# Expert rows weighted and added to the residual in DRAM, and a result copied from DRAM in single rows

## The chip, the cores and the metric

One core of a Trainium2 chip. The time is in device microseconds (us) for one execution of the whole program. A time with its profile comes from one profiled execution, whose span runs from the first instruction to the last.

## What is computed

A batch of 8 images and texts is embedded and concatenated to 8 x 192 tokens of width 192; a hybrid block (windowed softmax attention, a linear attention, an MLP) and an attention layer follow, and then a mixture of 8 experts with top-2 routing. Only the last matters here:

```python
logits = (x @ w_g).reshape(N, E)                       # N = 1536 tokens, E = 8
router_probs = softmax(where(sel, logits, NEG_INF))    # over the two chosen experts
exp_mask = exp_mask * (exp_rank < cap)                 # cap = 480 rows an expert
xb = einsum('nec,nd->ecd', sec_mask, xf)               # rows sent to each expert
h = gelu(einsum('ecd,edf->ecf', xb, fc_w) + fc_b)
out = einsum('ecf,efd->ecd', h, pj_w) + pj_b
y = einsum('nec,ecd->nd', cb_weight, out)              # weighted sum of at most two rows
```

The result is the residual `x` plus `y`, as `[8, 192, 192]` in float32.

## The kernel before

The tokens are worked on as four pairs of sequences, two pairs at a time: streams X and Y run interleaved by a string written out by hand (`WOVEN`), in two halves (`u` = 0, 1). A pair is three tiles of 128 tokens: one of image tokens of both sequences, and one of text tokens for each. At the end of a half, `choose` picks each token's two experts from its logits, TensorE counts ranks, and `find_slots` turns them into slot numbers (`sidx`). `choose(0)` stands on VectorE (DVE) at the end of the first half; `find_slots(0)` comes some steps into the second, in `a_xT`; `choose(1)` and `find_slots(1)` come when both streams are done. GpSimd (POOL) then scatters the normalized token rows to the experts' slots in DRAM (`xb_rows`, L1342). A row has 193 numbers; the last is the token's home: its second choice goes to row `2n + 2` of `home_rows`, its first to `2n + 1`, and between the two scatters DVE subtracts 1 from that number (`first_ids`, L1183). Slots that nobody takes stay zero, and their home is one of 960 spare rows.

The residual plus the rows' sums is kept in SBUF as `hx_all` (L1334, `f_ln2`). SP fills the slots of `xb_rows` and all 3072 rows of `home_rows` with zeros at the start (L428, L430), ahead of the second half's tokens.

The experts run in turn, two (`j` = 0, 1) for each `u` of a loop of four. For each, SP loads weights (`expert_in`) and the 4 x 120 rows (`rows_in`, L451); TensorE (PE) turns the rows (L502), multiplies to the hidden layer (`first_product`) and back (`second_product`), 120 slots at a time, into two banks in turn. DVE adds the bias from PSUM (L1257) and raises `ob`; PE waits for `ob` before it uses a bank again. POOL scatters each tile of 120 rows to `home_rows` (`rows_home`, L1389). PE works on the next expert meanwhile.

When all scatters have landed, SP gathers `home_rows` in four transfers of 576 KB (L471), one for a pair. DVE multiplies each row by its weight `wgt` and adds: two operations for each of 12 tiles, 24 in all (L1274), the first of a tile with `hx_all`. SP stores each pair in three transfers (L475, L477). The weights are worked out on DVE after `find_slots(1)` (L1229 to L1238), from one exponential on ScalarE (ACT, L929).

Of the kernel before, what the change touches and what calls it, by code (L numbers as in the profile page):

```python
# [29 lines left out]
P = 128  # L30
D = 192
# [24 lines left out]
ROW = D + 1  # L56
HOME = 1 + 2 * TOKENS
# [32 lines left out]
def build(nc, d, out):  # L90
    ctx = ExitStack()
    with ctx:
# [157 lines left out]
        FILL_X, FILL_Y = 10, 8  # L250
        fill_x, fill_y = EXPERTS * CAP * ROW // P // FILL_X, 2 * TOKENS * D // P // FILL_Y
        zrow = hx_all[:, PAIRS // 2:PAIRS, :, :].rearrange("p a t d -> p (a t d)")
        assert max(fill_x, fill_y) <= PAIRS // 2 * TILES * D
        ZFILL = 16 * (FILL_X + FILL_Y)
        R = Named()
        NT = PAIRS * TILES
        for name, shape, dt in (("m", [P, 2, NT], F32), ("eq", [P, NT, EXPERTS], F32),
# [10 lines left out]
                                ("wgt", [P, PAIRS, TILES, 2], F32),  # L268
# [20 lines left out]
        g_rows = [(X, Y)[p // 2].work[:, (p % 2) * TILES * 2 * D:(p % 2 + 1) * TILES * 2 * D]  # L289
                  .rearrange("p (t k n) -> p t k n", t=TILES, k=2) for p in range(PAIRS)]  # L290
        y_out = cut(X.g_work, 0, NT, D)
# [6 lines left out]
        for j in range(2):  # L298
            for s, per in (("fc_in", 112), ("pj_in", 16), ("xb_in", 16), ("xbT_ps", 2), ("xbT", 2),
                           ("bp_in", 16), ("fc_ps", 6), ("he", 6), ("pj_ps", 4), ("ob", 4), ("home", 3), ("carried", SLOT_TILES), ("st", 16 * SLOT_TILES)):  # L300
# [3 lines left out]
        gat = [sem(f"gathered{j}") for j in range(PAIRS)]  # L304
        sem("ymid")
        sem("yout")
# [43 lines left out]
        def _(sp):  # L350
# [75 lines left out]
            zy = home_dram[1:HOME, :].rearrange("(k p r) n -> k p (r n)", p=P, k=FILL_Y)  # L426
# [30 lines left out]
            expert_in(0, 1)  # L457
            for j in range(3):
# [8 lines left out]
            homes = home_dram[1:HOME, :].rearrange("(a t p k) d -> a p t k d", a=PAIRS, t=TILES, p=P)  # L467
# [4 lines left out]
            for p in range(PAIRS):  # L472
                sp.wait_ge(SEM["yout"], TILES * p + 1)
                for b in range(2):
# [1019 lines left out]
```

## Time and profile before

| | us |
|---|---|
| median of 3 runs | 680.06 |
| range of these | 677.39 to 683.76 |
| the profiled execution's own time | 680.68 |
| its span | 678.5 |
| PE busy | 557.8 (82%) |
| DVE busy | 321.5 (47%) |
| DMA engines, mean rate over the span | 53 GB/s |

The profile gives busy time by engine, groups of instructions by line, the chain of work that ended last, and windows of time. A line such as `L485` or `L108` is a helper's and belongs to many callers; the names of the tiles tell them apart. `work_y` holds the experts' rows and results, `w_m` and `w_tok` the experts' weights, since the buffers are used again.

### The profile page before, as it was taken

The page shows a single profiled execution, that of the slowest core. Times are in us where ns is not written, and L with a number is a line of the kernel's source. Part 1 is how long each engine was busy: PE and PEld are TensorE (multiplying, and loading weights), DVE is VectorE, ACT ScalarE, POOL GpSimd, SP SyncE. Part 2 cuts the span into 40 slices and gives each one's busy share as a digit, 9 for nine tenths or more (in the row PEclk, how much of TensorE's full clock was granted, in tenths as well). Part 3 has the DMA queues.
Part 4 walks back from the last instruction along what each step waited for, and adds up shares of the span by engine and source line. Part 5 has one row for each costly group of instructions (what it writes and reads, how often), then busy time and mean ns, then how long its engine had stood idle before and what let it go on. Part 6 is the DMA issues. An engine that isn't in the chain of part 4 may idle for free.

```text
span 678.5 us, 11538 instructions
## 1 busy us (share of the span) xinstructions
PE 557.8 (82%) x4782; PEld 361.7 (53%) x4782; DVE 321.5 (47%) x849; ACT 178.5 (26%) x283; POOL 118.4 (17%) x181
## 2 busy tenths in 40 slices
PE   4797988899998778889888899888603999999990
PEld 3554545566754466545455567545501666666650
DVE  1567559455467645774787464745530111111104
ACT  1423421022332412234220323224100322222220
POOL 5100000032100121300012231000342222222230
PEclk9799967589999987999887999969755999999995
DMA  9870000000000000100000004100012244444306
GB/s 244 213 281 2 1 2 1 1 1 0 1 1 2 4 22 1 36 2 1 2 19 18 1 0 110 44 2 2 0 42 74 51 120 119 120 119 119 85 23 214
DMA packets 38985, 35.63 MB, mean 53 GB/s; under 512 B 12465, under 2 KB 33175, under 8 KB 38938
## 3 DMA queue, kind: packets, MB, share of 16 engines
q1 hardware_dynamic: 36250, 29.63, 15.8%
q0 software_dynamic: 2688, 5.33, 2.6%
q8 instruction: 36, 0.59, 0.4%
q14 instruction: 11, 0.09, 0.0%
HBM read 23.11 MB, written 11.82 MB: 51 GB/s over the span
## 4 chain that ended last, share of the span: by engine, by line
PE 65%; DVE 21%; POOL 4%; ACT 4%; issue 4%; DMA 2%; POOLq 0%; DVEq 0%; ACTq 0%; SPq 0%
PE ps_y L485 32%; PE ps_x L485 29%; DVE negm_x L1015 3%; DVE negm_y L1015 1%; PE ps_x L502 1%; DVE xhat_y L993 1%; DVE xhat_x L993 1%; DVE work_y L1072 1%; DVE g_work_x L1274 1%; DVE negm_x L1013 1%; DVE work_x L1072 1%; POOL xb_rows L1342 1%; DVE st_y L979 1%; POOL rs_y L1313 1%; PE ps_y L496 1%
## 5 line engine op out<-in xcount | busy, mean ns | idle before, releaser
L1257 DVE TENSOR_TENSOR work_y<-ps_y,b_pj 120x192 f32<-120x192 f32 x32 | 11.5, 358 | 125.9 <-PE ps_y L485 125.9
L1311 POOL TENSOR_TENSOR ve_x<-mv_x,eps 128x3 f32<-128x3 f32 x14 | 2.7, 192 | 256.8 <-DVE mv_x L983 256.8
L485 PE MATMUL ps_y<-work_y 16*128 16x128 f32 (+4 forms) x864 | 39.4, 343 | 4.3 <-ACT OT_y L820 2.7
L485 PE MATMUL ps_x<-work_x 16*128 16x128 f32 (+4 forms) x864 | 38.2, 337 | 2.1 <-ACT OT_x L820 1.3
L1342 POOL DMA_INDIRECT xb_rows<-xh_all,r_sidx x24 | 23.4, 977 | 93.1 <-DVE xh_all L1183 66.4
L947 ACT ACTIVATE work_x<-ps_x,b_fc 128x480 f32<-128x480 f32 x32 | 19.4, 657 | 75.5 <-PE ps_x L485 75.5
L485 PEld LDWEIGHTS ps_y<-work_y 16*128 16x128 f32 (+3 forms) x864 | 26.4, 180 | 22.1 <-issue 15.3
L485 PEld LDWEIGHTS ps_x<-work_x 16*128 16x128 f32 (+3 forms) x864 | 25.5, 175 | 19.3 <-issue 17.0
L1389 POOL DMA_INDIRECT home_rows<-work_y,home x32 | 32.0, 1001 | 7.6 <-issue 7.6
L485 PE MATMUL ps_y<-w_tok,work_x 128*120 128x192 f32 x192 | 32.0, 327 | 0.0
L485 PE MATMUL ps_y<-w_m,work_x 128*120 128x192 f32 x192 | 31.9, 326 | 0.0
L485 PEld LDWEIGHTS ps_y<-w_tok,work_x 128*120 128x120 f32 x192 | 31.0, 183 | 0.7 <-issue 0.7
L485 PEld LDWEIGHTS ps_y<-w_m,work_x 128*120 128x120 f32 x192 | 31.1, 183 | 0.0
L502 PE MATMUL ps_x<-identf,work_y 120*128 120x120 f32 x64 | 9.1, 291 | 24.5 <-DMA work_y<-xb_rows 24.5
L485 PE MATMUL ps_x<-g_work_y,w_fc 128*128 128x480 f32 (+1 forms) x64 | 25.3, 657 | 1.3 <-ACT g_work_y L905 1.3
L1035 DVE STREAM_TRANSPOSE rec_x<-OT_x 128x384 f32<-128x384 f32 x18 | 10.3, 574 | 29.7 <-ACT OT_x L820 29.7
L1387 POOL TENSOR_TENSOR pool_carrier<-eps 128x1 f32<-128x1 f32 x32 | 5.9, 183 | 103.1 <-DVE work_y L1257 102.7
L874 ACT ACTIVATE work_x<-ps_x 128x1792 f32<-128x1792 f32 x8 | 13.3, 1663 | 38.9 <-PE ps_x L485 38.9
L502 PEld LDWEIGHTS ps_x<-identf,work_y 120*128 120x128 f32 x64 | 7.2, 151 | 29.5 <-issue 29.5
L485 PE MATMUL ps_x<-g_work_y,w_m 128*128 128x480 f32 (+1 forms) x64 | 22.6, 597 | 0.0
L820 ACT ACTIVATE OT_y<-ps_y 128x384 f32<-128x384 f32 x18 | 8.8, 490 | 51.1 <-PE ps_y L485 51.1
L1015 DVE TENSOR_REDUCE negm_y<-ps_y 128x8 f32<-128x1536 f32 x12 | 21.0, 1750 | 0.0
(288 smaller groups left out, 1115.7 us busy)
## 6 DMA issues: line engine op xcount, KB each, us to landing
xb_rows<-hx_all SPq DMA_DIRECT2D x10, 289.5 KB, 6.1
work_y<-xb_rows SPq DMA_DIRECT2D x8, 361.9 KB, 5.7
home_rows<-hx_all SPq DMA_DIRECT2D x8, 288.0 KB, 5.7
w_m<-e_pj_dram SPq DMA_DIRECT2D x4, 576.0 KB, 4.1
w_tok<-e_pj_dram SPq DMA_DIRECT2D x4, 576.0 KB, 4.2
w_fc<-e_fc_dram SPq DMA_DIRECT2D x8, 144.0 KB
w_m<-e_fc_dram SPq DMA_DIRECT2D x8, 144.0 KB, 2.3
work_x<-home_rows SPq DMA_DIRECT2D x2, 576.0 KB, 4.4
```

Of the source, the lines that this page charges most:

```text
L485: return pe.matmul(out_, lhsT, rhs, start=start, stop=stop, skip_group_check=skip)
L502: return [pe.transpose(ps[:, s, at], rows[:, s * P // 2:s * P // 2 + P], identf[0:n, 0:n]) for s in range(2)]
L820: return act.activation(dst, src, ACT.Copy)
L874: act.activation(c.PT[g % 2][:], c.ps[:, :, 0:W_FULL], ACT.Exp).then_inc(SEM[f"{c.n}_P"], 1)
L947: act.activation(heT[:, m, :], ps[:, 0:CAP], ACT.Gelu, bias=b_fc[j][:, m:m + 1]).then_inc(SEM[n + "he"], 1)
L993: dve.tensor_scalar(c.norms[name].dst(t), c.norms[name].src(t), c.mv[:, t, 0:1], c.rs[:, t:t + 1], ALU.subtract, ALU.mult).then_inc(SEM[f" ...
L1015: dve.tensor_reduce(c.negm[:, 1:3, :, HD + g].rearrange("p t h -> p h t"), c.ps[:, :, P:W_Q].rearrange("p h (t k) -> p h t k", t=2), AX, A ...
L1035: dve.transpose(c.rec[:], o).then_inc(SEM[f"{n}_div"], 1)
L1072: dve.tensor_tensor(c.PT[g % 2][:], c.ps[:, :, 0:W_FULL], keep01[:].unsqueeze(1).to_broadcast([P, GH, W_FULL]), ALU.mult)\
L1257: dve.tensor_tensor(ob[j][:, t, :], Y.ps[0:SLOTS, 2 + t % 2, 0:D], b_pj[j][0:SLOTS, :], ALU.add)\
L1342: pool.indirect_dma_start(out=xb_dram, out_offset=bass.IndirectOffsetOnAxis(ap=R.sidx[:, p, t, k:k + 1], axis=0), in_=xh_all[:, p, t, :], ...
L1389: pool.indirect_dma_start(out=home_dram, out_offset=bass.IndirectOffsetOnAxis(ap=home[j][:, t:t + 1], axis=0), in_=ob[j][:, t, :], in_offs ...
```

## The change

The expert's result is weighted in the expert stage, and its scatter adds it to the residual in DRAM. For this a row of `xb_rows` gets one number more (194), the token's weight for that expert; both of a token's choices now have the same home, row `n + 1`, and `home_rows` has half as many rows.

- The eight zero fills of `home_rows` go. SP stores `hx_all` there instead, in four transfers, after the first two experts' weights are loaded.
- The exponential is taken per half on ACT (`second_odds`), in the first half ahead of a stream's `h0` copy. On DVE the subtraction for it moves into `choose`, ahead of the copy `fb`. `second_weights(u)` writes the second choice's weight into the rows after `find_slots(u)`, and POOL's scatters of second choices wait for it. `first_weights` copies in the first choice's weight where `first_ids` subtracted 1.
- The late ranks and the weights `wgt` go.
- DVE scales each tile after its bias; PE waits for the bias alone (`biased`), POOL and SP for the scale (`ob`). `rows_in` waits for `ob` as well.
- POOL scatters with `compute_op=ALU.add`. Before an expert's first scatter it waits for all four of the expert before.
- The gathers, the 24 operations and the 12 stores at the end go. `copy_out` copies from `home_rows` to the result, DRAM to DRAM: SP the even rows of each sequence, ACT the odd ones, four transfers each. By splitting even from odd, every row of 768 bytes is a piece of its own.

```diff
-ROW = D + 1
-HOME = 1 + 2 * TOKENS
+ROW = D + 2
+HOME = 1 + TOKENS
...
+        def copy_out(eng, odd):
+            sums = home_dram[1:HOME, :].rearrange("(a t b s two) d -> two t b a s d", a=PAIRS, t=TILES, b=2, two=2)
+            texts = home_dram[1:HOME, :].rearrange("(a t s two) d -> two t a s d", a=PAIRS, t=TILES, two=2)
+            rows = out.rearrange("(a b) (s two) d -> two b a s d", b=2, two=2)
+            for b in range(2):
+                eng.dma_start(rows[odd, b, :, 0:IMG // 2, :], sums[odd, 0, b]).then_inc(SEM["ystored"], 16)
+                eng.dma_start(rows[odd, b, :, IMG // 2:SEQ // 2, :], texts[odd, 1 + b]).then_inc(SEM["ystored"], 16)
...
-            for k in range(FILL_Y):
-                sp.dma_start(zy[k], zrow[:, 0:fill_y]).then_inc(SEM["zfill"], 16)
...
             def rows_in(u, j):
                 need_last(sp, f"e{j}_xbT_ps", u)
+                need_last(sp, f"e{j}_ob", u)
...
+            sums = home_dram[1:HOME, :].rearrange("(a t p) d -> a p t d", a=PAIRS, t=TILES)
+            for c in (X, Y):
+                need(sp, f"{c.n}_hx", TURNS - 1)
+            for p in range(PAIRS):
+                sp.dma_start(sums[p], hx_all[:, p, :, :]).then_inc(SEM["summed"], 16)
...
-            for p in range(PAIRS):
-                sp.dma_start(g_rows[p], homes[p]).then_inc(gat[p], 16)
...
+            copy_out(sp, 0)
+            sp.wait_ge(SEM["ystored"], 16 * 8)
...
                 if j == 1:
-                    need(pe, "e0_ob", u)
+                    need(pe, "e0_biased", u)
...
+            def second_odds(u):
+                act.wait_ge(SEM["dm"], u + 1)
+                n = slice(AT_ONCE * u, AT_ONCE * (u + 1))
+                act.activation(R.ex[:, n], R.dm[:, n], ACT.Exp).then_inc(SEM["exp_d"], 1)
...
             def a_h0(c, u, g):
+                if u == 1 and not first_to(c, ("f", "logit", 0)):
+                    second_odds(0)
...
+            for j in range(2):
+                need(act, f"e{j}_st", EXPERTS // 2 - 1)
+            copy_out(act, 1)
...
+                dve.tensor_tensor(R.dm[:, n], R.m[:, 1, n], R.m[:, 0, n], ALU.subtract).then_inc(SEM["dm"], 1)
                 dve.tensor_copy(R.fb[:].rearrange("p a t k e -> p (a t) k e")[:, n], R.first[:, n, :, :])\
                    .then_inc(SEM["fbcast"], 1)
...
+            def second_weights(u):
+                n = slice(AT_ONCE * u, AT_ONCE * (u + 1))
+                dve.wait_ge(SEM["exp_d"], u + 1)
+                link(dve.tensor_scalar(R.den[:, n], R.ex[:, n], 1.0, None, ALU.add))
+                link(dve.reciprocal(R.p[:, 0, n], R.den[:, n]))
+                dve.tensor_tensor(weights[:, STREAMS * u:STREAMS * (u + 1), :],
+                                  R.ex[:, n].rearrange("p (a t) -> p a t", t=TILES),
+                                  R.p[:, 0, n].rearrange("p (a t) -> p a t", t=TILES), ALU.mult).then_inc(SEM["ids"], 1)
...
                     dve.tensor_tensor(ob[j][:, t, :], Y.ps[0:SLOTS, 2 + t % 2, 0:D], b_pj[j][0:SLOTS, :], ALU.add)\
+                       .then_inc(SEM[n + "biased"], 1)
+                    need(dve, n + "biased", u, t + 1)
+                    dve.tensor_scalar(ob[j][:, t, :], ob[j][:, t, :], xb[j][:, t, D + 1:D + 2], None, ALU.mult)\
                        .then_inc(SEM[n + "ob"], 1)
...
             def rows_home(u, j):
+                if j == 1:
+                    need(pool, "e0_st", u)
+                else:
+                    need_last(pool, "e1_st", u)
...
-                                            in_=ob[j][:, t, :], in_offset=None).then_inc(SEM[f"e{j}_st"], 16)
+                                            in_=ob[j][:, t, :], in_offset=None, compute_op=ALU.add).then_inc(SEM[f"e{j}_st"], 16)
+
+            pool.wait_ge(SEM["summed"], 16 * PAIRS)
```

## Rows read from the trace of the kernel before

**Rows 1.** The page, parts 1 and 2: PE's busy share, and its busy tenths by slice.
```profile
PE 557.8 (82%) x4782; PEld 361.7 (53%) x4782; DVE 321.5 (47%) x849; ACT 178.5 (26%) x283; POOL 118.4 (17%) x181
...
PE   4797988899998778889888899888603999999990
```

**Rows 2.** Chain of waits, 655 to 679 us: start us, length us, what.
```profile
660.96 2.51 DMA home_rows<-work_y,home
...
663.53 3.84 DMA work_x<-home_rows
...
667.40 7.33 DVE g_work_x L1274 x22
```

**Rows 3.** Timeline of the tail: start us, us, engine, line, operation, out<-in, idle before.
```profile
660.14 0.36 DVE L1257 TENSOR_TENSOR work_y<-ps_y,b_pj 120x192 f32<-120x192 f32 x1 [1.59 <-PE ps_y L485]
...
660.96 1.00 POOL L1389 DMA_INDIRECT home_rows<-work_y,home  x1 [0.18 <-issue]
...
675.91 0.59 SPq L477 DMA_DIRECT2D out_dram<-g_work_x  x1
```

**Rows 4.** DMA issues: out<-in, queue, count, KB each, median us from issue to landing.
```profile
home_rows<-hx_all SPq DMA_DIRECT2D x8, 288.0 KB, 5.7
...
out_dram<-g_work_x SPq DMA_DIRECT2D x8, 48.0 KB, 2.0
```

**Rows 5.** Windows again, ahead of the routing scatters and among the zero fills.
```profile
480.00:500.00 20.00, 7.76 (x47) 6.99 (x46) 10.36 (x47) 2.75 (x5) 5.04 (x7) 0.58 0.00 0
...
28.00:34.00 6.00, 5.79 (x46) 3.77 (x45) 3.20 (x11) 2.46 (x5) 0.55 (x1) 1.00 1.09 343
...
40.00:46.00 6.00, 5.66 (x43) 3.08 (x42) 4.17 (x8) 0.98 (x2) 0.00 (x0) 1.00 1.05 402
```

**Rows 6.** Timeline of the second half's routing, DVE and POOL.
```profile
493.57 0.16 DVE L1224 TENSOR_TENSOR r_dm<-r_m 128x12 f32<-128x12 f32 x1
...
497.42 0.17 DVE L1178 CAST r_sidx<-r_dumpv 128x12 int32<-128x12 f32 x1
...
498.22 0.17 DVE L1234 TENSOR_SCALAR r_den<-r_ex 128x12 f32<-128x12 f32 x1
498.41 1.06 POOL L1342 DMA_INDIRECT xb_rows<-xh_all,r_sidx  x1 [13.28 <-DVE r_sidx L1178]
...
498.69 0.17 DVE L1236 TENSOR_TENSOR r_p<-r_ex,r_p 128x12 f32<-128x12 f32 x1
```

**Rows 7.** Timeline at the turnover between the halves, ACT and DVE.
```profile
259.03 0.33 ACT L820 ACTIVATE h_y<-ps_y 128x192 f32<-128x192 f32 x1 [7.29 <-PE ps_y L485]
...
275.59 0.17 DVE L1178 CAST r_sidx<-r_dumpv 128x12 int32<-128x12 f32 x1
275.68 0.69 DVE L1013 TENSOR_REDUCE negm_x<-ps_x 128x4 f32<-128x512 f32 x1
```

**Rows 8.** Groups by line and form: busy us, mean ns of one, idle before.
```profile
L993 DVE TENSOR_SCALAR xhat_x<-xln_x,mv_x,rs_x 128x192 f32<-128x192 f32 x12 | 3.8, 376 | 5.0 <-POOL rs_x L1313 5.0
```

**Rows 9.** Expert stage: timeline, a window, and landings at L451 and L1389.
```profile
610.70 1.00 POOL L1389 DMA_INDIRECT home_rows<-work_y,home  x1 [0.18 <-issue]
611.08 0.36 SPq L451 DMA_DIRECT2D work_y<-xb_rows  x1
...
618.02 1.04 PE L502 MATMUL ps_x<-identf,work_y 120*128 120x120 f32 x8
...
622.36 1.00 POOL L1389 DMA_INDIRECT home_rows<-work_y,home  x1 [0.52 <-issue]
...
612.00:614.00 2.00, 2.00 (x8) 0.68 (x4) 0.00 (x0) 1.21 (x2) 0.00 (x0) 1.00 0.67 231
...
DMA to landing us min/median/max: 3.8/5.7/5.8
...
DMA to landing us min/median/max: 2.5/2.5/6.2
```

**Rows 10.** Windows of 2 us in the tail: busy by engine, PEclk, DMA share, GB/s.
```profile
666.00:668.00 2.00, 0.00 (x0) 0.00 (x0) 0.60 (x2) 0.00 (x0) 0.00 (x0) 0.50 1.05 395
```

More of the change, by code:

```diff
@@ L303, in build @@
         AT_ONCE = STREAMS * TILES
-        gat = [sem(f"gathered{j}") for j in range(PAIRS)]
-        sem("ymid")
-        sem("yout")
+        sem("summed")
         sem("ystored")
@@ L786, in second_product @@
                 if j == 1:
-                    need(pe, "e0_ob", u)
+                    need(pe, "e0_biased", u)
                 else:
-                    need_last(pe, "e1_ob", u)
+                    need_last(pe, "e1_biased", u)
                 for t in range(SLOT_TILES):
                     if t >= 2:
-                        need(pe, n + "ob", u, t - 1)
+                        need(pe, n + "biased", u, t - 1)
                     for m in range(MT):
@@ L927, in _ @@
             })
-            act.wait_ge(SEM["dm"], 1)
-            act.activation(R.ex[:], R.dm[:], ACT.Exp).then_inc(SEM["exp_d"], 1)
+            second_odds(1)
             def scaled_rows(u, j):
@@ L1113, in _ @@
             lg = logits[:].rearrange("p a t e -> p (a t) e")
-            ids = xh_all[:, :, :, D]
+            ids, weights = (xh_all[:, :, :, n] for n in (D, D + 1))
             desc_b = desc[:].unsqueeze(1).to_broadcast([P, AT_ONCE, EXPERTS])
@@ L1178, in find_slots, with first_weights @@
                 dve.tensor_copy(sidx, dumpv).then_inc(SEM["slots"], 1)
-            def first_ids(j, pairs):
+            def second_weights(u):
[6 more added lines that the diff above has]
+                                  R.p[:, 0, n].rearrange("p (a t) -> p a t", t=TILES), ALU.mult).then_inc(SEM["ids"], 1)
+            def first_weights(j, pairs):
                 dve.wait_ge(scat[j], 16 * (AT_ONCE if j == 0 else TILES))
-                dve.tensor_scalar(ids[:, pairs, :], ids[:, pairs, :], -1.0, None, ALU.add).then_inc(SEM["ids"], 1)
+                dve.tensor_copy(weights[:, pairs, :], R.p[:, 0, :].rearrange("p (a t) -> p a t", t=TILES)[:, pairs])\
+                   .then_inc(SEM["ids"], 1)
             def a_xT(c, u, g):
@@ L1187, in a_xT @@
                     find_slots(0, c.ps)
+                    second_weights(0)
             def f_logit(c, u, g):
@@ L1194, in f_logit @@
                     dve.wait_ge(SEM["ld_route"], LOADED["route"])
-                    dve.tensor_scalar(ids, home_id[:], 1.0, None, ALU.add).then_inc(SEM["ids"], 1)
+                    dve.tensor_scalar(ids, home_id[:], 0.5, 0.5, ALU.mult, ALU.add).then_inc(SEM["ids"], 1)
                     for w in (X, Y):
@@ L1223, in _ @@
             choose(1)
-            dve.tensor_tensor(R.dm[:], R.m[:, 1, :], R.m[:, 0, :], ALU.subtract).then_inc(SEM["dm"], 1)
             find_slots(1, X.ps)
-            late = R.base[:, PAIRS, 0, :].unsqueeze(1).to_broadcast([P, AT_ONCE, EXPERTS])
-            second, kept_ = (b[:, 0:STREAMS, :, 1, :].rearrange("p a t e -> p (a t) e") for b in (R.rank, R.kept))
-            link(dve.tensor_tensor(second, second, late, ALU.add))
-            link(dve.scalar_tensor_tensor(out=kept_, in0=second, scalar=float(CAP), in1=R.first[:, 0:AT_ONCE, 1, :],
-                                          op0=ALU.is_lt, op1=ALU.mult))
-            link(dve.tensor_reduce(R.ks[:, 0:STREAMS, :, 1].rearrange("p a t -> p (a t)"), kept_, AX, ALU.add))
-            dve.wait_ge(SEM["exp_d"], 1)
-            link(dve.tensor_scalar(R.den[:], R.ex[:], 1.0, None, ALU.add))
-            link(dve.reciprocal(R.p[:, 0, :], R.den[:]))
-            link(dve.tensor_tensor(R.p[:, 1, :], R.ex[:], R.p[:, 0, :], ALU.mult))
-            for k in range(2):
-                link(dve.tensor_tensor(R.wgt[:, :, :, k], R.ks[:, :, :, k],
-                                       R.p[:, k, :].rearrange("p (a t) -> p a t", t=TILES), ALU.mult))
+            second_weights(1)
             for j in range(1, 3):
-                first_ids(j, slice(STREAMS + j - 1, STREAMS + j))
+                first_weights(j, slice(STREAMS + j - 1, STREAMS + j))
             def expert(u, j):
@@ L1264, in _ @@
                     expert(u, j)
-            for p in range(PAIRS):
-                dve.wait_ge(gat[p], 16)
-                for k, done_ in enumerate(("ymid", "yout")):
-                    for t in range(TILES):
-                        n = TILES * p + t
-                        if k == 1:
-                            dve.wait_ge(SEM["ymid"], n + 1)
-                        dve.scalar_tensor_tensor(out=y_out[:, n, :], in0=g_rows[p][:, t, k, :],
-                                                 scalar=R.wgt[:, p, t, k:k + 1],
-                                                 in1=hx_all[:, p, t, :] if k == 0 else y_out[:, n, :],
-                                                 op0=ALU.mult, op1=ALU.add).then_inc(SEM[done_], 1)
         @block.gpsimd
```

33 lines of the change are left out of this document (10 added, 23 removed).

## The prediction

> **What bounds the kernel now.** I read the page's first two parts for the whole, the chain of waits for the turning points, the timeline for single instructions, and the windows for the rate of the DMA engines. PE is the bound: 82% of the span [rows 1]. Its row of busy tenths shows two holes, and the change works in both: about 490 to 520 us, where the second half's tokens are routed, and the last 18 us, where PE has finished [rows 1]. The chain names the tail's parts: the last scatter of expert rows, 2.51 us; the first of four gathers, 3.84 us; then 24 DVE operations, of which the chain merges 22 into 7.33 us, each pair's stores following behind them [rows 2]. From the last product's bias add at 660.14 to the end of the span, 678.5, are 18.4 us [rows 3]. Through the eight experts before it PE's tenths stand at 9, and nothing but PE sets that pace [rows 1].
>
> The profiled execution took 680.68 us, of which 678.5 are span; the median of the runs shown is 680.06. I make the sum in span, add it to the profiled execution's own time, and carry the difference over to the median.
>
> **What goes and costs or gives nothing by itself.** Eight zero fills of 288 KB go from the start [rows 4]. They were issued behind every weight load, and no engine waits for what follows them on SP, the second half's tokens, before that half begins, so I count 0. Three late operations and two weight products after the last `sidx` cast go; they ran beside the scatters, so 0 too. Four stores of the residual are added to SP after `expert_in(0, 1)`, waiting for `hx`. PE, DVE and POOL don't wait for them before the first expert's scatter. From 480 to 500 us the DMA engines move nothing (share 0.00) [rows 5], and four transfers of the size of a zero fill, which landed in 5.7 us [rows 4], are done before the routing scatters start at 498.41 [rows 6]. If that cover were gone, they would cost their 5.7 us once. On SP they stand before the waits for the routing scatters, which end later than they do, so the queue behind them loses nothing. The early exponential on ACT goes in ahead of the copy of `h_y` at 259.03, where ACT had been idle for 7.29 us [rows 7]; its input comes from `choose`, some operations earlier. Hidden.
>
> **Routing: what lies on the path.** DVE is on the chain in both turnovers. `choose` gets one more operation ahead of `fbcast`; the same subtraction now stands behind it and is 0.16 us long [rows 6], of which back to back I count 0.14 each time. `second_weights` puts three dependent operations behind the `sidx` cast. Today they start at 498.22 and, for the third, at 498.69, and this is 0.17 long [rows 6]: 0.65 in all. In the first half they delay the row maximum, which starts 0.09 us after the cast begins [rows 7]. In the second half POOL must wait for them before the first scatter. The sum is 2 x (0.14 + 0.65) = 1.6 us. The lower bound is 0.9: POOL's first scatter starts 0.8 us after the cast ends, with DVE still busy [rows 6], and if that gap is a start-up that can run meanwhile, the second half gives its share back. The upper bound is 2.0, with 0.2 for the added wait instructions.
>
> **Experts.** Each slot tile gets a second DVE operation, a scale from SBUF to SBUF. The nearest row is a scale of 128x192 at 376 ns [rows 8]; with 0.05 us of handover the scatter starts 0.43 us later. PE waits for `biased`, so its banks come free as before; DVE has 1.59 us idle between tiles [rows 3]. POOL now waits for the previous expert's four scatters. The last of these is issued at 610.70 and the next expert's first at 622.36, 11.7 us later, while landing takes 2.5 us, at worst 6.2 [rows 9]. An accumulating scatter must be nearly twice as slow as the worst plain one before this wait counts. Cost: 0.
>
> **The tail.** The bias add starts at 660.14 and takes 0.36; the scale, 0.43 with its handover; POOL's carrier and the gap to the issue, about 0.46 [rows 3]. The scatter starts at 661.39 where it was 660.96, and as a plain one it lands at 663.90. What adding in DRAM costs is not in this trace. Below stands no surcharge; above, the landing of a read of `home_rows` in front of it, 3.84 us [rows 2]. The row it is nearest to is the scatter itself: the same 120 rows, with one more read per row. I take 1.0, near the low end, since the long read moved 576 KB and a scatter 92 KB. So the sums are complete at 664.9.
>
> Then SP and ACT issue four copies each, at 0.59 us apiece, as the stores' issues take today [rows 3]. Together they move 1536 rows of 768 B, 1.18 MB. The question is over how many of the 16 engines a copy is spread. Every large transfer of the kernel before has at least 32 partitions outermost, most of them 96 to 128. Each copy of `copy_out` has `a`, the four pairs, outermost on both sides, with 32 or 64 rows within. I take it that a transfer is split along that outermost count only, so that four engines carry everything. One engine, when full, moves 343 / (16 x 1.09) = 19.7 GB/s in one stretch, 402 / (16 x 1.05) = 23.9 in another [rows 5]; and in the tail 395 / (16 x 1.05) = 23.5 [rows 10]. With 21.5, the middle, 295 KB per engine take 13.7 us, between 12.3 and 15.0. On top comes what a small store costs, 2.0 us [rows 4]. End: 664.96 + 2.0 + 13.7 = 680.7, and with the routing's 1.6 the span is 682.3, against 678.5: +3.8.
>
> The Trainium skill, "DMA: Bandwidth & Descriptors", section "Why a DMA increments its semaphore by 16 and not by 1", says that a DMA runs on the largest number of engines up to 16 that divides the outermost count of both sides, and that SP and ACT use the lowest-numbered ones. By that rule both queues' copies would share the same four engines, as in my sum; no row of this trace can show it. The section "Issuing engines are not separate DMA queues" of that page adds that a second issuing queue saves only issue time, and by it ACT's four copies would bring no bandwidth.
>
> **Rivals.**
> *Sixteen engines (faster).* If the copies spread over all engines, 1.18 MB at 16 x 21.5 = 344 GB/s take 3.4 us, 5.4 with the fixed 2.0; issuing (3 x 0.59 = 1.8, then 2.0 to land) would end earlier. End 664.96 + 5.4 = 670.4, span 672.0, which is -6.5, or 673.6 against the median. For it: the tail today reaches 395 GB/s [rows 10], and nothing here shows a transfer on few engines. Against it: no transfer here has so small an outer count. It decides from six engines on: between 664.96 and 678.5 less the routing's 1.6 lie 11.9 us, 9.9 without the fixed 2.0, and in these 5.5 engines move 1.18 MB at 21.5 GB/s each.
>
> *Adding in DRAM delays the next expert's rows (slower).* The fetch of expert rows is issued at 611.08 and lands after at most 5.8 us; PE needs it at 618.02 [rows 9]. The slack is 1.1 us, 0.7 once the scale has moved the issue. The last two scatters of the expert fly beside it; if each reads its 92 KB as well, 184 KB at the 231 GB/s of that stretch [rows 9] take 0.8 us, so the stall is 0.1. If adding occupies the engines three times as long as a plain transfer of those bytes, it is 2.4 us, and PE stalls 1.7 us for each of six fetches: 10 us more, 694. It decides from 0.7 us per fetch on. Against it: the DMA engines' share there is 0.67 [rows 9], so a third of them is free.
>
> *The copy from DRAM to DRAM is slow in itself.* No such transfer is in the trace. If a row takes half as long again as 768 B at 21.5 GB/s, four engines need 20.5 us: 690.9. On sixteen engines it would be 5.1 us, still 4.8 us less than now.
>
> **How the numbers follow.** Four engines 0.50; sixteen (or at least six) 0.32; rows late 0.08; slow copy on four 0.10. The likeliest gives 680.06 + 3.8 = 683.9, say 684. Its own range is from 681 (routing 0.9, no surcharge, 12.3 us) to 688 (2.0, 3.8, 15.0). The whole range is 672 to 690: 672 holds the greater part of the sixteen-engine case, 690 leaves out most of the stalls and the slowest copies. A measurement of this kernel can tell about 1% from no change, that is 673.3 and 686.9. Sixteen engines fall under 673.3 nearly half the time: faster 0.18. Slower takes the rows and the slow copy, 0.18, and a share of the first case's top, 0.06: 0.24. The same: 0.58.
>
> **What would show each step.** Copies: the share of DMA busy in the last stretch, about 0.25 over 14 us for four engines, near 1 over 4 us for sixteen. Adding: the landing of the scatters, 3.5 us against 2.5, and POOL's issue near 1.0. Fetch: PE idle ahead of the transposes of L502. Routing: the first routing scatter's start, 1.4 to 1.6 us after 498.41 together with the first turnover. I am wrong if the span ends below 675, which only a wide copy can do, or if PE waits in the expert stage.

## The result, and the profile after

| | before | after |
|---|---|---|
| median (us) | 680.54 of 4 runs | 689.75 of 4 runs |
| range of these | 677.39 to 683.76 | 689.29 to 690.33 |
| the profiled execution's own time | 680.68 | 689.47 |
| its span | 678.5 | 687.3 |
| mean granted clock | 0.891 | 0.882 |

The ratio is 1.0141, 95% interval 1.0108 to 1.0174: the changed kernel is slower by 9.2 us. The forecast was 684.0 in a range of 672 to 690, with "the same" as the likeliest. The time lies within the range's last quarter microsecond, and in the class that I gave 0.24.

The page of the kernel after, parts 2 and 3 (busy tenths and granted clock in 40 slices of 17.2 us; queues with packets, MB and share):

```profile
PE   4787998899997878879888999978503999999970
...
PEclk9899977589999987999875899999655999999995
...
q0 software_dynamic: 5760, 5.34, 5.0%
```

and the clock row of before:

```profile
PEclk9799967589999987999887999969755999999995
```

PE's last slice is empty, as in [rows 1], and so are three tenths of the one before it: the tail has grown, not shrunk. And the clock row has "758" in its 21st to 23rd slice, 344 to 395 us, where before has "879". Apart from the scattered rows' one number more, all that the change has there is one copy of 0.16 us on DVE at 352.44 (`first_weights`), where before has the subtraction of `first_ids`, 0.17 us.

The single instructions that the prediction named, in the timeline of after, in order of time:

```profile
235.28 1.40 POOL L1329 TENSOR_TENSOR hx_all<-x_x,h_x 128x576 f32<-128x576 f32 x1
...
276.20 0.17 DVE L1185 CAST r_sidx<-r_dumpv 128x12 int32<-128x12 f32 x1
...
276.70 0.17 DVE L1193 TENSOR_TENSOR xh_all<-r_ex,r_p 128x6 f32<-128x6 f32 x1
276.79 0.69 DVE L1019 TENSOR_REDUCE negm_x<-ps_x 128x4 f32<-128x512 f32 x1
...
496.14 0.18 DVE L1210 COPY logits<-ps_y 128x24 f32<-128x24 f32 x1 [2.38 <-PE ps_y L482]
...
504.62 1.06 POOL L1337 DMA_INDIRECT xb_rows<-xh_all,r_sidx  x1 [13.85 <-DVE xh_all L1193]
...
525.17 1.83 PE L499 MATMUL ps_x<-identf,work_y 120*128 120x120 f32 x8 [25.25 <-DMA work_y<-xb_rows]
528.28 4.41 PE L482 MATMUL ps_x<-g_work_y,w_fc 128*128 128x480 f32 x8 [1.28 <-ACT g_work_y L909]
...
665.29 1.60 POOL L1389 DMA_INDIRECT home_rows<-work_y,home  x1 [0.18 <-issue]
665.47 0.36 DVE L1262 TENSOR_TENSOR work_y<-ps_y,b_pj 120x192 f32<-120x192 f32 x1 [1.03 <-PE ps_y L482]
665.86 0.59 DVE L1265 TENSOR_SCALAR work_y<-work_y 120x192 f32<-120x192 f32 x1
666.54 0.59 POOL L1387 TENSOR_TENSOR pool_carrier<-eps 128x1 f32<-128x1 f32 x1
667.31 1.59 POOL L1389 DMA_INDIRECT home_rows<-work_y,home  x1 [0.18 <-issue]
670.94 0.74 SPq L346 DMA_DIRECT2D out_dram<-home_rows  x1
...
674.19 2.81 ACTq L347 DMA_DIRECT2D out_dram<-home_rows  x1
```

The same instructions of before, in its timeline, where they don't stand above already:

```profile
234.74 1.40 POOL L1334 TENSOR_TENSOR hx_all<-x_x,h_x 128x576 f32<-128x576 f32 x1
...
490.51 0.18 DVE L1191 COPY logits<-ps_y 128x24 f32<-128x24 f32 x1 [2.38 <-PE ps_y L485]
...
518.75 1.83 PE L502 MATMUL ps_x<-identf,work_y 120*128 120x120 f32 x8 [24.54 <-DMA work_y<-xb_rows]
521.88 5.47 PE L485 MATMUL ps_x<-g_work_y,w_fc 128*128 128x480 f32 x8 [1.29 <-ACT g_work_y L905]
```

The lag is how much later after reaches an instruction than before does. Read at instructions that both have, it splits the 8.8 us of span without a rest ("predicted" is the forecast's term for the stretch):

| stretch | lag at its end | its share | predicted |
|---|---|---|---|
| start to `hx_all` | 235.28 - 234.74 = 0.54 | +0.54 | 0 |
| first turnover, to `negm_x` | 276.79 - 275.68 = 1.11 | +0.57 | 0.79 |
| the second half's tokens, to `logits` | 496.14 - 490.51 = 5.63 | +4.52 | 0 |
| second routing, to the first transposes | 525.17 - 518.75 = 6.42 | +0.79 | 0.79 |
| eight experts, to the last bias add | 665.47 - 660.14 = 5.33 | -1.09 | 0 |
| tail: 687.3 - 665.47 = 21.83, before 18.36 | 8.8 | +3.47 | +2.2 |

The parts that the change touches come out near the forecast, 4.8 us together (0.57 + 0.79 + 3.47) against 3.8. Half the loss is in a stretch that it all but leaves alone. The windows show what differs there: the granted clock of PE (columns as in [rows 5]: window, length, busy PE, PEld, DVE, ACT, POOL with counts, PEclk, DMA share, GB/s). First before, then after, and last in the second block after in the copies:

```profile
350.00:360.00 10.00, 9.16 (x118) 5.70 (x115) 7.88 (x12) 0.98 (x2) 2.88 (x3) 0.84 0.09 31
360.00:370.00 10.00, 6.73 (x106) 3.93 (x106) 7.45 (x18) 0.74 (x2) 4.03 (x5) 0.68 0.10 31
370.00:380.00 10.00, 9.38 (x41) 7.71 (x40) 7.49 (x19) 0.23 (x1) 3.85 (x4) 0.81 0.00 0
...
440.00:460.00 20.00, 16.82 (x227) 8.82 (x227) 10.75 (x17) 5.63 (x5) 0.00 (x0) 0.74 0.01 2
```

```profile
350.00:360.00 10.00, 7.14 (x131) 4.28 (x132) 9.25 (x17) 0.98 (x2) 2.87 (x3) 0.69 0.10 31
360.00:370.00 10.00, 10.00 (x51) 6.84 (x54) 2.55 (x8) 0.00 (x0) 0.00 (x0) 0.50 0.01 2
370.00:380.00 10.00, 7.60 (x91) 4.72 (x76) 7.07 (x14) 0.98 (x2) 4.03 (x5) 0.50 0.09 30
...
440.00:460.00 20.00, 14.84 (x238) 8.66 (x242) 14.81 (x16) 2.95 (x3) 0.00 (x0) 1.00 0.01 2
...
676.00:680.00 4.00, 0.00 (x0) 0.00 (x0) 0.00 (x0) 0.00 (x0) 0.00 (x0) 0.50 0.27 93
```

Before, PE's clock averages 0.68 to 0.84 from 350 to 380 us. After, it lies at 0.50, the lower level of 1.2 GHz, for 20 us together, and PE is busy 10.00 of 10.00 in 360 to 370: it has work and does it at half speed. The 4.52 us are only what is left of a greater loss. A copy of ACT, `OT_y`, starts at 361.81 in before and at 370.65 in after: the lag has grown to 8.8 us there. It then shrinks again to 5.5, since before has a fall of its own at 440 to 460 us (0.74), where after stands at 1.00.

In the copies the DMA engines' share is 0.27 at 93 GB/s; four of sixteen would be 0.25, and 93 / (16 x 0.27) = 21.5 GB/s for each busy engine.

The scatters, in the groups by line and form, from the first expert on, after:

```profile
L1389 POOL DMA_INDIRECT home_rows<-work_y,home x32 | 51.2, 1601 | 7.5 <-issue 7.0 <-DVE home L1258 0.5
L1387 POOL TENSOR_TENSOR pool_carrier<-eps 128x1 f32<-128x1 f32 x32 | 13.3, 415 | 83.6 <-DVE work_y L1265 83.6
...
L1265 DVE TENSOR_SCALAR work_y<-work_y 120x192 f32<-120x192 f32 x32 | 13.3, 416 | 1.1
```

and the landings of L1389 (first) and of the fetch of expert rows L452 (second), by their lines:

```profile
DMA to landing us min/median/max: 3.5/3.7/6.5
...
DMA to landing us min/median/max: 3.6/6.0/6.3
```

A scatter that adds is issued in 1.60 us instead of 1.00 and lands after 3.7 us instead of 2.5 [rows 9].

### The profile page after: what moved, and what is told of

Its sections match the earlier page's. It is cut to its first block, busy times and chain, and to the rows that moved or that the text cites. A ratio compares the mean times of both kernels' runs of the same rounds, so it can differ in the third digit from the quotient of the medians.

```text
span 687.3 us, 11533 instructions
## 1 busy us (share of the span) xinstructions
PE 558.5 (81%) x4766; PEld 365.1 (53%) x4782; DVE 326.2 (47%) x856; ACT 178.6 (26%) x284; POOL 138.7 (20%) x181
## 3 DMA queue, kind: packets, MB, share of 16 engines
q0 software_dynamic: 5760, 5.34, 5.0%
## 4 chain that ended last, share of the span: by engine, by line
PE 64%; DVE 19%; ACT 4%; POOL 4%; issue 4%; DMA 2%; POOLq 0%; DVEq 0%; ACTq 0%; SPq 0%
PE ps_y L482 31%; PE ps_x L482 28%; DVE negm_x L1021 3%; DVE negm_y L1021 2%; PE ps_x L499 1%; DVE xhat_y L999 1%; DVE work_y L1078 1%; DVE negm_x L1019 1%; DMA xb_rows<-xh_all,r_sidx 1%; DVE work_x L1078 1%; DVE st_y L985 1%; POOL rs_y L1308 1%; PE ps_y L493 1%; ACT OT_x L817 1%; PE ps_x L493 1%
## 5 line engine op out<-in xcount | busy, mean ns | idle before, releaser
L1389 POOL DMA_INDIRECT home_rows<-work_y,home x32 | 51.2, 1601 | 7.5 <-issue 7.0
L1387 POOL TENSOR_TENSOR pool_carrier<-eps 128x1 f32<-128x1 f32 x32 | 13.3, 415 | 83.6 <-DVE work_y L1265 83.6
L1021 DVE TENSOR_REDUCE negm_x<-ps_x 128x8 f32<-128x1536 f32 x12 | 21.0, 1749 | 0.0
```

What stands on the lines that cost most here:

```text
L1021: dve.tensor_reduce(c.negm[:, 1:3, :, HD + g].rearrange("p t h -> p h t"), c.ps[:, :, P:W_Q].rearrange("p h (t k) -> p h t k", t=2), AX, A ...
L1387: pool.tensor_tensor(pool_carrier[:, SLOT_TILES * j + t:SLOT_TILES * j + t + 1], eps[:, 0:1], eps[:, 0:1], ALU.add)\
L1389: pool.indirect_dma_start(out=home_dram, out_offset=bass.IndirectOffsetOnAxis(ap=home[j][:, t:t + 1], axis=0), in_=ob[j][:, t, :], in_offs ...
```

## The experiments

Ratios are against the kernel before, timed on the same chip; where two kernels are compared with each other I use these ratios or runs of one chip.

### Is the copy narrow, and is that its whole cost?

**e1_wide** puts the rows outermost on both sides of each copy, with the pairs inside.

```diff
-eng.dma_start(rows[odd, b, :, 0:IMG // 2, :], sums[odd, 0, b])
+eng.dma_start(rows[odd, b, :, 0:IMG // 2, :].rearrange("a s d -> s a d"), sums[odd, 0, b].rearrange("a s d -> s a d"))
```

(the texts' copy likewise). Expected:

> The changed kernel with one edit: each of the eight copies from DRAM to the result has the rows of a sequence (32 or 64) outermost and the four pairs inside; the same pieces of 768 bytes, from the same two queues. Theory (a copy runs on four engines, because four is its outermost count): the copies now spread over sixteen engines, and the stretch from their first issue to the end of the span shrinks from 16.4 us to 5 to 7; the DMA share there rises from 0.27 to 0.7 or more; the time is 9.5 to 11.5 us below the changed kernel's 689.75, about 679. Rival (a row from DRAM to DRAM is slow by itself, or the two queues are the limit): the stretch stays within 2 us of 16.4.

Measured: 681.54 (680.27 to 686.96, 10 runs), ratio 1.0022 (0.9992 to 1.0051). A window of its profile, span 679.5:

```profile
674.00:676.00 2.00, 0.00 (x0) 0.00 (x0) 0.00 (x0) 0.00 (x0) 0.00 (x0) 0.50 0.89 250
```

and its first copy, in the timeline:

```profile
672.05 0.64 SPq L346 DMA_DIRECT2D out_dram<-home_rows  x1
```

From the first copy to the end are 679.5 - 672.05 = 7.4 us, against 687.3 - 670.94 = 16.4. That is a little more than the 5 to 7 expected, and the time is 2.5 us above the 679 expected. The share of busy engines rises from 0.27 to 0.89, with no byte less. So the copy was slow because of the outermost count of four, and a copy from DRAM to DRAM is not slow in itself. The profile gives only the mean share of the engines, so that they were four is read from 0.27, which is little more than 4/16. The Trainium skill's rule, "DMA: Bandwidth & Descriptors", section "Why a DMA increments its semaphore by 16 and not by 1" (the number of engines follows from the outermost counts of both sides), agrees: outermost 4 gives a share of 0.27, outermost 32 or 64 one of 0.89. But the kernel only gets back to where it was before the change, so the loss elsewhere is real. **e11_wide_again** is e1 once more, on the chip of e9 and e12.

> e1_wide again, beside the changed kernel on the same chip: 8 to 9.5 us below e10_changed_again, group by group, since only the last copies differ.

It took 682.00 (680.66 to 687.3, 12 runs), ratio 1.0037 (1.0013 to 1.0061).

### Does the second queue bring anything?

**e2_wide_sp** is e1 with all eight copies on SP; **e8_narrow_sp** is the changed kernel with all eight on SP. The edit of both:

```diff
             copy_out(sp, 0)
+            copy_out(sp, 1)
...
-            for j in range(2):
-                need(act, f"e{j}_st", EXPERTS // 2 - 1)
-            copy_out(act, 1)
```

> As e1_wide, but SP issues all eight copies and ACT none. If the second queue only saves issue time: eight issues of about 0.6 us each take 4.8 us where four took 2.4, so the end comes 1.5 to 2.5 us later than e1_wide's. If the two queues have bandwidth of their own: later by more than 3 us. If the engines' transfer time covers the issues: within 1 us.

> The changed kernel with all eight copies issued by SP and none by ACT, the four pairs outermost as in the changed kernel. If both queues share the same four engines: the stretch from the first copy to the end stays at 16 to 17 us. If each queue has four engines, or bandwidth, of its own: 25 us or more.

e2: 682.59 (681.25 to 688.27, 10 runs), ratio 1.0045 (1.0013 to 1.0077); copies from 671.03 to 679.5, 8.5 us against 7.4. e8: 690.63 (1 run), copies from 672.12 to 688.5, 16.4 us, and a DMA share of 0.27, the same as with two queues. In its timeline the first four issues take 0.61 to 0.75 us, and the fifth is long:

```profile
674.91 2.46 SPq L346 DMA_DIRECT2D out_dram<-home_rows  x1
```

On wide copies the second queue is worth 1 us of issue time, less than the 1.5 to 2.5 expected. On narrow ones it is worth nothing, as when SP's and ACT's copies use the same four engines. Both parts agree with the section "Issuing engines are not separate DMA queues" of the Trainium skill's page "DMA: Bandwidth & Descriptors", that a second issuing engine saves only issue time.

### What does adding in DRAM cost?

**e3_no_add** leaves the addition out: the scatters are plain writes, and all waits stay.

```diff
-in_=ob[j][:, t, :], in_offset=None, compute_op=ALU.add)
+in_=ob[j][:, t, :], in_offset=None)
```

> The changed kernel with the experts' scatters as plain writes (the addition to the residual and of the two experts is left out; all waits stay). If adding is what makes POOL's scatter take 1.6 us and land after 3.7: the issue returns to 1.0 and the landing to 2.5, the last scatter starts about 1.25 us after the last bias add instead of 1.84, and the tail is 1.5 to 2 us shorter. PE's pace in the expert stage stays at 17.0 us an expert, since the slack was not used up. The time is 687.5 to 688.5. Rival (the longer tail comes from the scale on DVE or the waits): the tail stays.

Measured: 688.22 (687.33 to 694.64, 4 runs), ratio 1.0150 (1.0084 to 1.0216). Groups by line and form, then the landings of L1389:

```profile
L1389 POOL DMA_INDIRECT home_rows<-work_y,home x32 | 32.0, 1001 | 7.6 <-issue 7.6
L1387 POOL TENSOR_TENSOR pool_carrier<-eps 128x1 f32<-128x1 f32 x32 | 5.9, 183 | 102.6 <-DVE work_y L1265 102.5
```

```profile
DMA to landing us min/median/max: 2.5/2.5/6.2
```

and its page, queues (after has 5760 packets there):

```profile
q0 software_dynamic: 2688, 5.34, 2.6%
```

The addition alone makes 1.00 into 1.60 us, 2.5 into 3.7 and 2688 packets into 5760, 96 more for each of the 32 scatters. In the tail, its bias add stands at 665.16, the scatter's issue at 666.33, the first copy at 668.90, the end at 685.3: 20.1 us, against 21.8 for after. So adding costs 1.7 us there: 1.84 - 1.17 = 0.7 ahead of the issue, 3.63 - 2.57 = 1.1 in the landing. The part ahead of the issue is POOL's own pace. The last expert's first scatter starts 1.6 us after its bias add in both kernels. The plain ones then catch up with PE, to 1.17 us by the fourth tile. The adding ones can't: they follow each other every 2.02 us (665.29, 667.31), PE makes a tile every 1.96 (DVE's bias adds at 663.51 and 665.47), and the fourth stands at 1.84. The interval of the whole time is too wide to show 1.7 us; the two profiles do.

### Do the missing zero fills matter?

**e9_fills_kept** is the changed kernel with the eight fills of before (`home_rows` is shorter now, so four of them write spare rows of `xb_rows`).

```diff
+            for part in (home_dram[1:HOME, :], xb_dram[DUMP:DUMP + TOKENS, :]):
+                zy = part.rearrange("(k p r) n -> k p (r n)", p=P, k=4)
+                for k in range(4):
+                    sp.dma_start(zy[k], zrow[:, 0:zy.shape[2]]).then_inc(SEM["zfill"], 16)
```

> The changed kernel with eight zero fills of about 288 KB kept at the start (four over the rows of home_rows, which the residual then overwrites, four over rows that nobody reads), so that SP's first 41 us issue as many transfers as in the kernel before. If the missing fills are what keeps the changed kernel out of the faster early course (the one whose granted clock stays full between 80 and 110 us and which ends 7 to 10 us earlier in other profiles): some executions come out 7 to 10 us under 689.5. If they have nothing to do with it: as e10_changed_again, within 1 us and with the same scatter.

690.52 (689.15 to 696.47, 6 runs), ratio 1.0160 (1.0123 to 1.0197). **e10_changed_again**, the changed kernel itself on the same chip:

> The changed kernel itself, beside the other three on one chip. Theory B (PE's clock takes one of a few courses, and the changed kernel's delays between the halves make the later fall, 354 to 385 us, the usual one): 689 to 690 as before, some 4.5 us of it the clock's; if the early course can come out either way, a second group of executions near 680. Rival (the times of the first four runs were luck of one chip): a median under 686.

690.33 (689.12 to 692.60, 6 runs), ratio 1.0143 (1.0116 to 1.0170). No difference: the fills cost nothing, as the prediction had it, and the changed kernel's loss comes again on another chip.

### Is it the half microsecond on DVE that moves PE's clock?

Theory: the operations that the change puts on DVE at the first turnover shift the second half's work against PE's clock, and cost more than their length. First I put them into the kernel before. **e4_before_pad**: the subtraction ahead of `fb` and three dependent operations after the first `sidx`, all without use.

```diff
+                if u == 0:
+                    link(dve.tensor_tensor(R.dm[:, n], R.m[:, 1, n], R.m[:, 0, n], ALU.subtract))
...
+                if u == 0:
+                    h = slice(0, AT_ONCE)
+                    link(dve.tensor_scalar(R.den[:, h], R.mc[:, h], 1.0, None, ALU.add))
+                    link(dve.reciprocal(R.p[:, 0, h], R.den[:, h]))
+                    link(dve.tensor_tensor(R.p[:, 1, h], R.mc[:, h], R.p[:, 0, h], ALU.mult))
```

> The kernel before, with only the changed kernel's additions to DVE at the turnover between the halves: one subtraction in the first choice of experts, and three small dependent operations (an add, a reciprocal, a product) after the first slot numbers; their results are not used. Theory A (each part costs what its operations take): 0.9 us more than the kernel before. Theory B (the 4 to 5 us that the changed kernel loses between 300 and 490 us come from PE's clock, which falls at other places when the work in front is moved by a fraction of a microsecond): the granted clock in 340 to 400 us shows the longer fall as in the changed kernel, and the time is 4 to 6 us more. Rival C (the loss comes from the transfers moved on SP): 0 to 1 us, with the clock as before.

690.93 (six runs from 690.8 to 693.4, four from 683.5 to 685.1), ratio 1.0110 (1.0069 to 1.0152). The kernel before has a median of 681.64 on that chip, so less than a microsecond of DVE work costs 9 us in the median, 7.5 by the ratio, which goes by means; 4 to 6 were expected. The profile is of the slowest execution, 693.4. Its timeline at `negm_x` and `logits`:

```profile
277.45 0.69 DVE L1013 TENSOR_REDUCE negm_x<-ps_x 128x4 f32<-128x512 f32 x1
...
504.13 0.18 DVE L1198 COPY logits<-ps_y 128x24 f32<-128x24 f32 x1 [2.38 <-PE ps_y L485]
```

That is 226.7 us for a stretch that takes 490.51 - 275.68 = 214.8 in before, with the same instructions. The long fall of after is there:

```profile
360.00:370.00 10.00, 10.00 (x40) 7.29 (x40) 2.60 (x5) 0.00 (x0) 0.00 (x0) 0.50 0.00 0
```

But e4 loses more than after does: its clock is also at 0.83 from 440 to 460 us and at 0.82 from 460 to 480, where after has 1.00.

**e5_pad_one** (only e4's first two lines) and **e6_pad_long** (only after the slots, but 14 operations):

```diff
+                    for _ in range(14):
+                        link(dve.tensor_scalar(R.den[:, h], R.mc[:, h], 1.0, None, ALU.add))
```

> The kernel before with one small operation more on DVE, the subtraction (0.16 us, and its handover) in the first choice of experts, nothing else. Theory B (any delay there moves the work against PE's clock): the granted clock stays at half from 354 to 385 us as with the larger pad, and the time is 4 us or more above the kernel before. Theory A (only the operations' own time counts): 0.2 us more. A middle theory (the fall needs the half microsecond that the changed kernel was late): as the kernel before, 0 to 0.5 us more.

> The kernel before with 14 small dependent operations on DVE after the first slot numbers, about 2.8 us; their result isn't used. Theory B: the clock's falls after 330 us again come otherwise than in the kernel before, and the time isn't the sum; between 2 us less and 10 us more than before plus 2.8. Theory A: the kernel before plus 2.8 us, with the clock as before.

e5: 680.67 (677.47 to 682.04, 10 runs), ratio 1.0016 (0.9989 to 1.0044). e6: six runs from 679.4 to 680.3 and four at 688.1, ratio 1.0053 (1.0005 to 1.0101). The kernel before has two groups on that chip, eleven runs from 677.3 to 678.3 and eight from 680.4 to 684.3, and so has e5, with three and seven. So the theory in its strong form, that any delay there costs more than itself, is wrong: the subtraction alone costs nothing that can be measured. The 14 operations take 3.05 us in e6's trace, and its groups lie at 680 and 688. In the profiles of e5 and e6, which both reach `hx_all` at 225 us, the long pad comes out cheaper than its length: 2.9 us more up to `negm_x`, then 218.4 us up to `logits` against 220.3. So the cost doesn't grow with the delay's length. That it goes by where the delay lands the work is the reading that is left, and no run shows it directly.

Then I took the operations off DVE in the changed kernel. **e7_pool_weights**: e1, with the odds and the second choices' weights of both halves on POOL.

```diff
-                dve.tensor_tensor(R.dm[:, n], R.m[:, 1, n], R.m[:, 0, n], ALU.subtract).then_inc(SEM["dm"], 1)
...
-                    second_weights(0)
...
-            second_weights(1)
...
+                pool.tensor_tensor(R.den[:, n], R.ex[:, n], one_p[:], ALU.add).then_inc(lc, 1)
+                pool.tensor_tensor(R.p[:, 0, n], R.den[:, n], neg_p[:], ALU.pow).then_inc(lc, 1)
```

> e1_wide with the second choices' odds and weights worked out on POOL, beside DVE's slot numbers, in both halves, so that DVE has nothing more than in the kernel before at the two turnovers. Theory B: the lag at 280 us (0.5) and at 496 us (0.8 more) is gone, the clock's falls come as in the kernel before, and with them the 4 to 5 us; the time is 5 to 6 us below e1_wide, 675 to 677, and below the kernel before. Rival (the changed kernel's loss before 490 us has another cause, such as the transfers moved on SP): only the 1.3 us of the operations come back, about 680.

671.78 (671.01 to 680.58, 5 runs), ratio 0.9879 (0.9835 to 0.9924), below the 675 to 677 expected. **e12_pool_again** is the same on the chip of e11:

> e7_pool_weights again, beside e11_wide_again on the same chip. Its first profile had the later fall of the clock although DVE had nothing more to do at the turnover, and a lag of 1.2 us from the start. If the weights on POOL save only what their operations take: 0.5 to 1.5 us below e11_wide_again, group by group. If they also restore the clock's later course: 5 us or more below in most executions.

675.26 (673.84 to 680.58, 7 runs), ratio 0.9911 (0.9886 to 0.9936), 6.7 us under e11, from operations that lie on the path for about 1.3 us in both halves. Both kernels are faster than before. But the profiled execution was the slowest of each, 680.58, so no trace of the two shows where the others gain.

The last three take the parts one at a time. **e13_pool_first** is e1 with only the first half's operations on POOL, **e14_pool_second** with only the second half's, **e15_narrow_pool** is the changed kernel, its narrow copies too, with both halves' on POOL.

> e1_wide with only the first half's odds and weights on POOL, the second half's still on DVE. Theory B (the half microsecond that DVE adds between the halves sets off the clock's later course): 5 to 6 us below e1_wide's 681.5 to 682, that is 676 to 677, nearly all of what both halves gave. Theory A: 0.5 us below, 681.3.

> e1_wide with only the second half's odds and weights on POOL. Theory B: 0.8 to 1 us below e1_wide, 680.8 to 681.2, since the clock's later course is over by then. If instead the second half is where the 5 us come from: 676 or less.

> The changed kernel with both halves' odds and weights on POOL and its copies left as they are, four pairs outermost. Theory B: 6 to 7 us below the changed kernel's 690, that is 683 to 684, and the last stretch still 16.4 us. Theory A: 1.3 us below, 688.7.

e13: 675.59 (671.35 to 676.23, 10 runs), ratio 0.9931 (0.9900 to 0.9962). e14: 679.26 (678.41 to 684.42, 10 runs), 0.9992 (0.9957 to 1.0028). e15: 684.41 (three runs from 679.9 to 680.4, seven from 684.1 to 684.9), 1.0045 (1.0014 to 1.0077). e13 and e15 come within half a microsecond of what the theory has for them, and e15's copies still take 16.0 us. e14 is 1.5 us under its range, no more than its interval allows. The timelines of e14, first, and e15 at `negm_x` and `logits`:

```profile
277.48 0.69 DVE L1021 TENSOR_REDUCE negm_x<-ps_x 128x4 f32<-128x512 f32 x1
...
496.86 0.18 DVE L1213 COPY logits<-ps_y 128x24 f32<-128x24 f32 x1 [2.38 <-PE ps_y L484]
```

```profile
276.95 0.69 DVE L1021 TENSOR_REDUCE negm_x<-ps_x 128x4 f32<-128x512 f32 x1
...
491.76 0.18 DVE L1200 COPY logits<-ps_y 128x24 f32<-128x24 f32 x1 [2.38 <-PE ps_y L484]
```

The second half's tokens take 219.38 us in e14 and 214.81 in e15. With the other profiled executions that reach `hx_all` between 234.6 and 236.0 us and whose clock stands at 0.69 from 100 to 150 us, read from the same two instructions:

| profiled kernel | first half's operations on | `hx_all` to `negm_x` | `negm_x` to `logits` |
|---|---|---|---|
| before | none | 40.94 | 214.83 |
| e15 | POOL | 40.98 | 214.81 |
| after, e1, e2, e3, e8, e9, e14 | DVE | 41.47 to 41.52 | 219.34 to 219.38 |
| e4 | DVE (padding) | 41.70 | 226.68 |

The seven with the operations on DVE agree to 0.04 us, whatever their copies, scatters or fills, and stand 4.5 us above the two without. e14 and e15 both have the second half's on POOL, so it is the first half's that do it. Each row but the third rests on one execution. The windows of e15 show a clock near that of before:

```profile
350.00:360.00 10.00, 8.57 (x128) 5.20 (x124) 9.16 (x14) 0.98 (x2) 2.87 (x3) 0.83 0.10 31
360.00:370.00 10.00, 6.73 (x98) 4.23 (x96) 7.46 (x18) 0.49 (x1) 4.03 (x5) 0.74 0.10 31
```

The lag of e15 to before is 1.23 us at `hx_all`, 1.27 at `negm_x` and 1.25 at `logits`: the loss is gone, and of the 4.3 us that its span of 682.8 has above before, 3.1 are in the tail.

Some executions run another course (the order of the clock's falls), with a higher clock early on (e13: 0.86 at 100 to 150 us, where after has 0.69), and `hx_all` some 10 us sooner. Of these, e11 with the operations on DVE and e13 with them on POOL:

```profile
267.90 0.69 DVE L1019 TENSOR_REDUCE negm_x<-ps_x 128x4 f32<-128x512 f32 x1
...
495.07 0.18 DVE L1210 COPY logits<-ps_y 128x24 f32<-128x24 f32 x1 [2.38 <-PE ps_y L482]
```

```profile
267.46 0.69 DVE L1021 TENSOR_REDUCE negm_x<-ps_x 128x4 f32<-128x512 f32 x1
...
487.78 0.18 DVE L1212 COPY logits<-ps_y 128x24 f32<-128x24 f32 x1 [2.38 <-PE ps_y L484]
```

227.2 us against 220.3; e10 has 227.2 and e5, with the subtraction alone, 220.3. There too the operations on DVE lose what the others keep, 6.9 us. e6, with its long pad, has 218.4. The profiled executions of e7 and e12, `hx_all` at 234.1 but the clock at 0.76 from 100 to 150 us, have 220.2 with the operations on POOL, and their clock stands at 0.50 from 360 to 380 us as in after. So their expected course didn't come in these executions, and POOL is no guarantee of 214.8. What the pairs show is that of two executions with the same start the one with the operations on DVE loses more.

## Why the prediction was wrong

**Copies: right.** "I take it that a transfer is split along that outermost count only, so that four engines carry everything": 0.27 of the DMA engines at 21.5 GB/s each, for 16.4 us where the sum had 2.0 + 13.7 = 15.7. The rival with sixteen engines is what e1 builds: 7.4 us where the rival had 5.4. The rival of a slow DRAM copy falls with e1, though its 690.9 is the number nearest to the 689.75 measured: it would have been right in the number and wrong in the place.

**Adding, landing: right.** 1.0 was taken on top of 2.5 from the issue's start. From the last scatter's issue at 667.31 to the first copy at 670.94 are 3.63, where the sum had 3.57 (661.39 to 664.96).

**Adding, issue: missed.** The step "the scale, 0.43 with its handover; POOL's carrier and the gap to the issue, about 0.46" took POOL as idle. The sum had 1.25 from the bias add to the scatter, and it took 1.84. The addition makes the instruction on POOL longer too, 1.60 against 1.00, so POOL, at 2.02 us a tile, is slower than PE at 1.96 and never catches up. I had costed the DRAM side alone, and named an issue near 1.0 as the sign of being right. These 0.59, the copies' 0.66 and the landing's 0.06 make the tail's 3.5 out of 2.2.

**Experts: right.** The scale, the wait for the expert before and the adding beside the fetch cost nothing: the fetch lands after at most 6.3 us, issued at 616.64 it is there before the transposes at 623.33, and PE takes the tiles without a gap. The -1.09 is no work saved: PE's first product after the routing is at half clock for less time, 4.41 us at 528.28 against 5.47 at 521.88. The rival of delayed rows didn't come. The residual's four stores, issued at 489.43, land in 3.0 us and are done before the routing scatters at 504.62, as forecast.

**Routing: right where it was counted, wrong in what was left out.** The three dependent operations and the subtraction cost 0.57 in the first half and, from `logits` to the transposes, 0.79 in the second, against 0.79 each. POOL's first scatter of the second half comes 6.21 us after 498.41, of which 5.63 are older, so 0.58 of the 0.79 stand ahead of it.

**The step that failed** is the sum over "Routing: what lies on the path". It takes each added DVE operation at its own length and assumes that all the rest of the kernel keeps its time; there was no term for PE's clock between the changed places. The 0.57 us of the first turnover brought 4.52 us behind them, more than the whole +3.8 of the forecast. Without that the span would be 4.3 us above before's, and the time about 685: "the same". e14 against e15, which differ in that stretch by the DVE operations of the first half, and the seven profiles that agree to 0.04 us show it; e4 shows that such operations lengthen the stretch without the rest of the change, by 11.9 us in its profile and so not by the same amount. That it could be a matter of the clock stood in the profile: the clock row of before has its falls in PE's busy slices, and the runs of one kernel lie 6 us apart. None of the signs of being wrong that the prediction names came: the span didn't end below 675, and PE didn't wait in the expert stage. That the time still lies inside 672 to 690 is luck, for the top of that range was kept for stalls and slow copies.

**Still open:** why PE's clock falls at one place and not at another. In after, PE was busy 10.00 of 10.00 us at 360 to 370 with the clock at 0.50, and in before the clock was back to 0.81 while PE was busy 9.38 of 10.00, so these rows don't tell the two apart by busy time. Nor is it known why e7 and e12 have the long fall without the operations on DVE. Open too are the 0.54 us ahead of `hx_all`: the kernels here differ there by 1 us and more with no change to that part. And no profile has caught one of the executions of e7 or e12 that ended at 671 to 677 us.

## What to carry to other kernels

Before a DMA is split to the finest pieces or over two queues, look at the outermost count on both sides: with 4 there a copy of 1.18 MB took 16.4 us, with 32 or 64 it took 7.4. A scatter that adds is costed twice, on the DMA side and in the issuing engine's instruction, and its pace is compared with the producer's. And a part of a microsecond on an engine that feeds a PE-bound stretch is not costed by its length alone: compare the clock row of the stretches behind it, give the range some microseconds more on the slow side (here it took 4.5), and try the same work on an idle engine, which here made 675.3 out of 682.0.

## What the runs showed of the hardware that was not expected

- `compute_op=ALU.add` on an indirect scatter of 120 rows of 768 B: issue on POOL 1.60 us against 1.00, landing 3.7 against 2.5, 96 packets more for each scatter (e3 against after).
- Beside these scatters neighbours get slower: POOL's carrier, an operation on one column, 0.18 to 0.78 us (mean 415 ns against 183 in e3), and DVE's scale of 120x192, 0.32 to 0.65 (mean 416 ns against 331 in e3).
- On the narrow copies, with the DMA share at 0.27, a late issuing instruction takes long: 2.81 us for ACT's fourth in after, 2.46 for SP's fifth in e8. On the wide ones (e1, e2) every one takes 0.59 to 0.82.
- The same instructions between the two halves' routing took 214.8, 219.4, 220.2 or 227.2 us with different courses of PE's clock, and each of these lengths came back within 0.15 us in another kernel; 218.4 (e6) and 226.7 (e4) were seen once each.
